# Turned score tiles copied in pairs out of two double PSUM banks, in a masked attention loop

## What was changed

Two double banks of 128 x 2 x 512 replace four single ones. Tiles 2m and 2m + 1 are turned into the halves of double bank m % 2, and one instruction copies both, on VectorE for even m and on ScalarE for odd m, always ahead of the engine's own work on tile 2m + 7. TensorE may turn tile 2m only when the copy of pair m - 2 is done.

```diff
-    T_BANKS = 4
-    COPIER = "DDAAADAADDDADADA"
-    ACT_TILES = [n for n in range(TILES) if COPIER[n] == "A"]
-    DVE_TILES = [n for n in range(TILES) if COPIER[n] == "D"]
-
-    COPY_AFTER = [3, 3, 0, 0, 0, 2, 0, 3, 1, 1, 1, 0, 2, 0, 2, 0]
-    COPY_AT = [n + LAG + after for n, after in enumerate(COPY_AFTER)]
+    PAIRS, T_PAIRS = TILES // 2, 2
+    COPIER = "DADADADA"
+    ACT_PAIRS = [m for m in range(PAIRS) if COPIER[m] == "A"]
+    DVE_PAIRS = [m for m in range(PAIRS) if COPIER[m] == "D"]
+
+    COPY_AFTER = [1, 1, 1, 1, 1, 1, 1, 1]
+    COPY_AT = [2 * m + 1 + LAG + after for m, after in enumerate(COPY_AFTER)]
...
-    ps_t = [ctx.enter_context(nc.psum_tensor(f"ps_t{i}", [128, N], F32)) for i in range(T_BANKS)]
+    ps_t = [ctx.enter_context(nc.psum_tensor(f"ps_t{i}", [128, 2, N], F32)) for i in range(T_PAIRS)]
...
-    def copy_tile(eng, m, b, par):
-        wait(eng, t_mm, TILES * b + m + 1)
-        if m in (ACT_TILES[0], DVE_TILES[0]):
+    def copy_pair(eng, m, b, par):
+        wait(eng, t_mm, TILES * b + 2 * m + 2)
+        if m in (ACT_PAIRS[0], DVE_PAIRS[0]):
             wait(eng, pv_mm, CREDIT + b - 1)
-        it, h = divmod(m, HEADS)
-        dst = p_t[par][:, h, :, it * 128:(it + 1) * 128]
-        src = ps_t[m % T_BANKS][:, :].rearrange("p (j i) -> p j i", j=T)
+        it, h = divmod(2 * m, HEADS)
+        dst = p_t[par][:, h:h + 2, :, it * 128:(it + 1) * 128]
+        src = ps_t[m % T_PAIRS][:, :, :].rearrange("p h (j i) -> p h j i", j=T)
         return dst, src
...
             wait(pe, p_done, TILES * b + n + 1)
-            if isinstance(b, int) and b == 0 and n < T_BANKS:
-                s, value = keep["bank_free"][S_BANKS + n]
-            else:
-                s, value = copied(n - T_BANKS, b) if n >= T_BANKS else copied(n - T_BANKS + TILES, b - 1)
-            wait(pe, s, value)
+            if isinstance(b, int) and b == 0 and n < 2 * T_PAIRS:
+                wait(pe, *keep["bank_free"][S_BANKS + n])
+            elif n % 2 == 0:
+                m = n // 2
+                wait(pe, *(copied(m - T_PAIRS, b) if m >= T_PAIRS else copied(m - T_PAIRS + PAIRS, b - 1)))
             for j in range(T):
-                mm = turned(pe, ps_t[n % T_BANKS][:, j * 128:(j + 1) * 128],
+                mm = turned(pe, ps_t[n // 2 % T_PAIRS][:, n % 2, j * 128:(j + 1) * 128],
                             s_raw[:, n % RING, j * 128:(j + 1) * 128], ident_r)
```

More of the change, by code:

```diff
@@ L1464, in attention_stage @@
     LAG = 5
-    T_BANKS = 4
-    COPIER = "DDAAADAADDDADADA"
-    ACT_TILES = [n for n in range(TILES) if COPIER[n] == "A"]
-    DVE_TILES = [n for n in range(TILES) if COPIER[n] == "D"]
-    COPY_AFTER = [3, 3, 0, 0, 0, 2, 0, 3, 1, 1, 1, 0, 2, 0, 2, 0]
-    COPY_AT = [n + LAG + after for n, after in enumerate(COPY_AFTER)]
-    for mine in (ACT_TILES, DVE_TILES):
+    PAIRS, T_PAIRS = TILES // 2, 2
[4 more added lines that the diff above has]
+    COPY_AT = [2 * m + 1 + LAG + after for m, after in enumerate(COPY_AFTER)]
+    for mine in (ACT_PAIRS, DVE_PAIRS):
         order = [COPY_AT[n] for n in mine]
@@ L1539, in started, with copied, pairs_before @@
         return not (isinstance(b, int) and b < ago)
[L1541 to L1547, removed]
+    def copied(m, b):
+        if m in ACT_PAIRS:
+            return t_act, len(ACT_PAIRS) * b + ACT_PAIRS.index(m) + 1
+        return t_dve, len(DVE_PAIRS) * b + DVE_PAIRS.index(m) + 1
+    def pairs_before(n, mine):
         return [(m, COPY_AT[m] // TILES) for m in mine if COPY_AT[m] % TILES == n]
-    def copy_tile(eng, m, b, par):
-        wait(eng, t_mm, TILES * b + m + 1)
-        if m in (ACT_TILES[0], DVE_TILES[0]):
+    def copy_pair(eng, m, b, par):
+        wait(eng, t_mm, TILES * b + 2 * m + 2)
+        if m in (ACT_PAIRS[0], DVE_PAIRS[0]):
             wait(eng, pv_mm, CREDIT + b - 1)
-        it, h = divmod(m, HEADS)
-        dst = p_t[par][:, h, :, it * 128:(it + 1) * 128]
-        src = ps_t[m % T_BANKS][:, :].rearrange("p (j i) -> p j i", j=T)
+        it, h = divmod(2 * m, HEADS)
+        dst = p_t[par][:, h:h + 2, :, it * 128:(it + 1) * 128]
+        src = ps_t[m % T_PAIRS][:, :, :].rearrange("p h (j i) -> p h j i", j=T)
         return dst, src
@@ L1628, in copy @@
         def copy(m, b, par):
-            dst, src = copy_tile(act, m, b, par)
+            dst, src = copy_pair(act, m, b, par)
             act.activation(dst, src, ACT.Copy).then_inc(t_act, 1)
@@ L1633, in batch @@
             for n in range(TILES):
-                for m, back in tiles_before(n, ACT_TILES):
+                for m, back in pairs_before(n, ACT_PAIRS):
                     if started(b, back):
@@ L1647, in tail @@
         def tail():
-            for m in ACT_TILES:
+            for m in ACT_PAIRS:
                 if COPY_AT[m] >= TILES:
@@ L1662, in copy @@
         def copy(m, b, par):
-            dst, src = copy_tile(dve, m, b, par)
+            dst, src = copy_pair(dve, m, b, par)
             dve.tensor_copy(dst, src).then_inc(t_dve, 1)
@@ L1681, in batch @@
             for n in range(TILES):
-                for m, back in tiles_before(n, DVE_TILES):
+                for m, back in pairs_before(n, DVE_PAIRS):
                     if started(b, back):
@@ L1696, in tail @@
         def tail():
-            late = [m for m in DVE_TILES if COPY_AT[m] >= TILES]
+            late = [m for m in DVE_PAIRS if COPY_AT[m] >= TILES]
             for m in late[:-1]:
@@ L1758, in batch @@
                     if k == 0:
-                        wait(pe, *keep["bank_free"][S_BANKS + T_BANKS])
-                        for m in (ACT_TILES[-1], DVE_TILES[-1]):
+                        wait(pe, *keep["bank_free"][S_BANKS + 2 * T_PAIRS])
+                        for m in (ACT_PAIRS[-1], DVE_PAIRS[-1]):
                             wait(pe, *copied(m, c))
@@ L1787, in tail @@
             transposes(TILES - LAG + 1, LAST_B)
-            for mine in (ACT_TILES, DVE_TILES):
-                wait(pe, *copied(max(m for m in mine if m <= early), LAST_B))
+            for mine in (ACT_PAIRS, DVE_PAIRS):
+                wait(pe, *copied(max(m for m in mine if 2 * m + 1 <= early), LAST_B))
             wait(pe, v_in[LAST_PAR], 16 * (LAST_B // 2 + 1))
```

## What the kernel has to compute

```python
HEADS, HEAD_DIM = 4, 32
q, k, v = split(layernorm_relu(x) @ W)           # each 16 x 4 x 512 x 32
mask = where(adj == 0, -inf, 0.0)                # 512 x 512, one for all
scores = einsum('bhid,bhjd->bhij', q, k) / sqrt(HEAD_DIM) + mask
attn = softmax(scores, axis=-1)
out = einsum('bhij,bhjd->bhid', attn, v)         # back to 16 x 512 x 128
x = x + out
```

## Where the time went without the edit

| | before |
|---|---|
| median of 3 executions | 648.84 us (646.23 to 650.37) |
| profiled execution, its own time | 647.61 us |
| span in the profile | 645.6 us |
| granted TensorE clock, mean | 0.991 |
| busy over the whole span | PE 95%, DVE 74%, ACT 62%, POOL 20% |
| attention, about 410 us to the end | 15 batches of nearly the same length |
| one batch in the chain of waits | 15.62 us (427.19 to 442.81 us, the same piece of two batches) |
| 430 to 620 us, largest waits of PE's matmuls | on ACT's copy L1630: 7.7 us in 13 waits, the longest 0.7 us |
| last score exponential to the end | 635.42 to 645.6 us |

### Its profile

How to read it: one execution, slowest core, us unless ns; L and a number is a source line. 1 busy time by engine, 2 the same in 40 slices (tenths; PEclk the granted TensorE clock), 3 DMA queues, 4 the chain that set the end, 5 groups by cost and what they waited for, 6 DMA issues and landing times.

```text
span 645.6 us, 12992 instructions
## 1 busy us (share of the span) xinstructions
PE 614.6 (95%) x3743; PEld 476.7 (74%) x3743; DVE 476.7 (74%) x1339; ACT 400.3 (62%) x951; POOL 128.5 (20%) x122
## 2 busy tenths in 40 slices
PE   8999999999899998999999978999999999999997
PEld 6688987899778997788897756666666666666664
DVE  6766552578534777325753679999999999999996
ACT  6354321233542334412224579999999999999995
POOL 6332253024320134400223600000000011000000
PEclk9999999999999998999999998999999999999999
DMA  3010200310444001351107899888888888888831
GB/s 118 18 50 16 67 17 1 115 33 34 164 159 135 32 32 51 140 185 48 33 17 246 172 332 355 174 189 186 187 185 186 185 189 184 184 187 181 189 101 38
DMA packets 48803, 82.57 MB, mean 128 GB/s; under 512 B 5120, under 2 KB 13952, under 8 KB 48640
## 3 DMA queue, kind: packets, MB, share of 16 engines
q1 hardware_dynamic: 48336, 82.07, 47.6%
q10 hardware_dynamic: 432, 0.07, 0.1%
HBM read 52.76 MB, written 29.36 MB: 127 GB/s over the span
## 4 chain that ended last, share of the span: by engine, by line
ACT 29%; PE 22%; issue 8%; DVE 2%; ACTq 0%; DVEq 0%
ACT v L1644 19%; ACT p_t L1630 8%; PE ps_z L1323 2%; PE ps_z L1328 2%; PE ps_z L1324 2%; PE ps_u L108 2%; PE ps_v L108 2%; PE ps_u L109 2%; PE ps_u L110 2%; PE ps_v L110 2%; PE ps_v L109 1%; PE ps_t L89 1%; PE ps_s L1749 1%; PE ps_k L89 1%; ACT o_t L1640 1%
## 5 line engine op out<-in xcount | busy, mean ns | idle before, releaser
L1644 ACT ACTIVATE v<-v,low 128x512 f32<-128x512 f32 x256 | 184.5, 736 | 2.4 <-DVE low L1691 2.4
L1691 DVE CUSTOM_DVE_ANT_0 v<-ps_s,pL 128x512 f32<-128x512 f32 x256 | 167.4, 682 | 3.7 <-issue 1.5
L89 PEld LDWEIGHTS ps_t<-ident,v_raw 128*128 128x128 f32 x1024 | 112.6, 141 | 44.0 <-ACT p_t L1630 10.6
L89 PE MATMUL ps_t<-ident,v_raw 128*128 128x128 f32 x1024 | 122.1, 243 | 13.1 <-ACT p_t L1630 10.6
L1749 PE MATMUL ps_s<-pL,pH 128*128 128x512 f32 x256 | 122.6, 480 | 2.2 <-DVE low L1691 1.1
L1664 DVE COPY p_t<-ps_t 128x512 f32<-128x512 f32 x128 | 88.0, 688 | 1.5 <-PE ps_t L89 1.5
L1630 ACT ACTIVATE p_t<-ps_t 128x512 f32<-128x512 f32 x128 | 76.8, 600 | 1.4 <-PE ps_t L89 1.2
L1749 PEld LDWEIGHTS ps_s<-pL,pH 128*128 128x128 f32 x256 | 48.2, 188 | 30.8 <-DVE low L1691 17.8
L108 PE MATMUL ps_v<-rH,ut 128*128 128x384 f32 x192 | 65.9, 343 | 5.1 <-DVE v L1231 5.1
L1615 POOL TENSOR_TENSOR o_n<-o_n,x 128x512 f32<-128x512 f32 x15 | 19.3, 1289 | 253.6 <-DVE o_n L1675 253.6
L110 PE MATMUL ps_v<-rH,ut 128*128 128x384 f32 x192 | 65.1, 339 | 0.0
(11 more groups left out here) (261 smaller groups left out, 1082.9 us busy)
## 6 DMA issues: line engine op xcount, KB each, us to landing
pH<-qk_dram SPq DMA_DIRECT2D x64, 256.0 KB, 6.8
pL<-qk_dram SPq DMA_DIRECT2D x64, 256.0 KB, 7.6
qk_dram<-qk SPq DMA_DIRECT2D x12, 512.0 KB, 3.3
x_ln<-in_x SPq DMA_DIRECT2D x16, 256.0 KB, 2.9
x_res<-in_x SPq DMA_DIRECT2D x16, 256.0 KB, 2.6
x_dram<-v SPq DMA_DIRECT2D x16, 256.0 KB, 3.1
v_sb<-v_dram SPq DMA_DIRECT2D x16, 256.0 KB, 9.3
x<-x_dram SPq DMA_DIRECT2D x16, 256.0 KB, 5.3
```

The source lines that it names most:

```text
L89: return pe.transpose(out.bitcast(F32R), raw, ident[:, :])
L1644: act.activation(s_ring[:, n % RING, :], s_ring[:, n % RING, :], ACT.Exp, bias=low[:, n:n + 1], scale=-1.0, accum_out=lsum[par][:, n:n + 1 ...
L1691: dve.tensor_tensor_reduce(s_ring[:, n % RING, :], ps_s[S_BANK[n]][:, :], mask[:, n // HEADS, :], -SCALE, 3.0e38, ALU.add, ALU.min, low[:, ...
```

## On the chip

Slower: a run takes 4.3% more time than it did.

The changed kernel takes 676.7 us (median of 4 runs, 674.26 to 678.04) against 648.8 us: the ratio is 1.043, 95% interval 1.040 to 1.046. It is slower by 28 us.

The account below looks back on a forecast made before the run. ScalarE was taken to set the pace, VectorE close behind. Per batch, minus 0.2, plus 0.8, plus 0.3 to 0.8 us gave about plus 1.2, or 18 us over 15 batches: 666 us, range 652 to 676.

Parts of the forecast that it names:

- the mechanism of the late release: A double bank is freed as a whole, only ahead of tile 2m+7; TensorE wants it at step 2m+9.
- What bounds the kernel: Where the change acts, ScalarE is busy 190.00 us of the window, VectorE 187.83, TensorE 180.07 with little room.
- What pairs give back: ScalarE's paired copies cost 0.90 us instead of 0.96; four save some 0.2 us a batch, about 3 us in all.
- The hole behind the values at step 8: Exponential 9 starts 4.6 us after the release, ScalarE has 3.7 us of work: a 0.8 us hole per batch.
- 0.3 to 0.8 of later holes: VectorE pays back its 1.9 us idle time late, ahead of exponentials 11 and 4: 0.3 to 0.8 us a batch.
- The way to not slower: TensorE's room absorbs the late releases, ScalarE stays full, only 3 us come off: 646 us; chance of within 1% 0.14.

## Afterwards

### Why the prediction was right in direction and wrong in size

The kernel was forecast slower, at 666 us with a range of 652 to 676. It took 676.7 us, 28 us slower instead of 17. The direction held, and so did the mechanism of the late release; the added time a batch, 1.2 us, was about a third short of 1.91, by the holes behind the first one.

**The main cause of the measured outcome.** TensorE got its banks for turned tiles back too late. The change copies each pair of ScalarE only ahead of exponential 2m + 7, and TensorE wants those banks at step 2m + 9, so TensorE runs hardly two tiles ahead of ScalarE. In 190 us its matmuls waited 23.4 us for ScalarE's copies, and 7.7 us before. With ScalarE's pair copies moved one or two tiles forward and nothing else altered, the changed kernel took 650.6 us instead of 676.7: 26 of the 28 us were the place of four copies in each batch. With VectorE's pairs moved one tile back it took 697.5 us in one execution, 21 us more, of which some 18 by an estimate were waits and the rest a lower granted clock. With single banks and single copies at the places of the pairs it took 668.4 us: most of the loss without any pair. The remaining 8 us come with merging at these places; that they come of two banks coming free together, at the end of a copy, fits the waits and was not tested apart. Place and merging go together: with the four single banks of the kernel before and seven of ScalarE's eight copies one tile later, the kernel took 652.1 us, only 4 us more.

**What bounds the kernel: right.** ScalarE was said to be full, VectorE nearly so, and TensorE to have a little room. In 190 us ScalarE was busy for 190.00 before and 172.73 after, so the loss is holes in it.

**What pairs give back: right.** The prediction had 0.90 us for a pair on ScalarE instead of 0.96, and 0.2 us a batch. A pair measured 0.90 us from start to start.

**The hole behind the values at step 8: right in its sum.** It was told as exponential 9 starting 4.6 us after TensorE gets a bank back, with 3.7 us of work for ScalarE in between. The trace after has 4.58 us (510.73 to 515.31) and 3.73 us of work, 0.85 us lost where 0.8 was forecast. It is not one hole: 0.52 us of it stand ahead of exponential 7, behind VectorE's pair copy, and 0.33 us ahead of exponential 9. VectorE's idle time was forecast at 1.9 us and is 1.33; it still had its own pair copy to do when the release came.

**The step that failed: "0.3 to 0.8 of later holes".** VectorE has about 0.2 us of slack in a batch and idles behind the values, and it was said to pay that back late, ahead of exponentials 11 and 4, for 0.3 to 0.8 us. ScalarE did stand there, but for longer: 0.92 and 0.28 us from start to start, with 0.06 us ahead of exponential 0 and a few hundredths beside them. Together 1.33 us a batch are lost between exponential 9 and the next release. The batch so grew by 0.85 + 1.33 - 0.2, about 2.0 us by this one batch and 1.91 in the mean of ten, instead of 1.2; over 15 batches that difference is the 11 us by which the forecast fell short.

The term was missed in two ways. The hole ahead of exponential 11 alone is larger than the whole term. The slack of a batch does not size it; the order of work behind the wait does: after minimum 9 VectorE has two minimums and a pair copy to do before minimum 11, 2.36 us, and ScalarE, which has just waited for minimum 9, has two exponentials, 1.41 us. The difference is about 0.9 us, the hole that was measured. Even with VectorE hardly idle before minimum 9, in the run with ScalarE's copies moved forward, 0.43 us of this hole stay. And the hole ahead of exponential 4 is no debt of the wait at step 8, as VectorE was ahead of its scores again by minimum 15. It follows a second late release at step 3, for which TensorE stands 1.07 us and which the sum did not have: with ScalarE's copies one tile earlier that wait was 0.31 us and the hole ahead of exponential 4 was gone, while VectorE still idled 0.73 us behind the values at step 8.

**The way to not slower: did not come.** For 646 us TensorE's room had to absorb the late releases. It did not: TensorE was busy for 180.07 of 190 us before, and stood for ScalarE's copies twice a batch after, 1.07 and 1.09 us. With the copies moved forward the changed kernel came within 0.3% of the kernel before (1.001 to 1.005), still not below: a batch of 15.85 us, with a hole left ahead of exponential 11, against some 15.4 us of work in ScalarE (16 x 0.706 + 4 x 0.905 + 0.475).

The Trainium skill, Perfetto Trace Analysis, section Optimization Strategy, says that the same gap repeating on the engine that should be saturated can mean that there is too little SBUF or PSUM for the next tile. This case agrees, with banks that come free late and not with fewer of them: idle times of 0.4, 0.2 and 0.8 us in ScalarE come back in every batch, and when the same four PSUM banks come free earlier only the last is left, at 0.33 us. The same page, section Optimizing Scalar/DVE Operations, says that grouping can improve throughput where the engine is saturated. Here the engine was saturated and the grouped copy cheaper by 0.05 us, and the kernel lost all the same, since the copies at these places also set when two banks came free.

### What to carry to other kernels

When copies out of PSUM are merged, look past the price of the instruction to the release: count, in steps of the slowest engine, how far the producer may run ahead once a bank comes free, and compare it with the longest burst that the producer must hide. Then follow each engine's own order behind the wait, tile by tile, until they are back in step, and do so for each late release of the batch: here the slack of a batch gave 0.3 to 0.8 us for what measured 1.33. The cheapest test of such a loss is to move the release by one step either way, with not one instruction changed: here one step earlier on ScalarE was worth 1.03 us a batch, and one later on VectorE cost 1.23 (18.77 against 17.54, both at full clock).

### What the runs showed of the hardware

One instruction that reads two neighbouring PSUM banks, while TensorE turns tiles into the other two, showed no penalty in its time: a pair took ScalarE 0.905 us where two singles take 0.95. By the start-to-start cost, 512 more columns took ScalarE 0.43 us (0.905 against 0.475), which leaves 0.05 us that do not depend on the width; VectorE took 0.53 us for them (1.13 to 1.14 against 0.61), which leaves 0.08 us. So merging two copies saves only 0.05 and 0.08 us here. The Trainium skill, Trainium Kernel Development and Optimization, section NeuronCore Architecture, gives ScalarE 1.2 GHz and VectorE 0.96 GHz; if one column takes one cycle, that makes an estimate of 0.43 and 0.53 us for 512 columns, and the costs just given agree. Perfetto Trace Analysis of the Trainium skill, section Optimizing Scalar/DVE Operations, states a fixed cost on PSUM of about 51 ns for ScalarE, which agrees, and of about 125 ns for VectorE, where this case measures 80 and the measurement decides.

The placement of a copy also weighed more than expected with no work changed at all: across the runs of one and the same set of instructions a batch took 15.85, 16.51, 17.54 and 18.77 us, all at full clock.
